# Graph network on one core: gathers that skip the rows of edges outside their group's block

### What is the reference?

```python
edge_index = jnp.stack([src, dst])
h = jnp.maximum(_layernorm(x, axis=-1), 0.0)
x = x + _L0_gnn_ref(h, ...)        # sums of neighbours' rows, batch norm
h = jnp.maximum(_layernorm(x, axis=-1), 0.0)
x = x + _L1_gnn_ref(h, ...)        # the attention, below
h = jnp.maximum(_layernorm(x, axis=-1), 0.0)
x = x + _L2_gnn_ref(h, ...)        # weighted sums of neighbours' rows
h = jnp.maximum(_layernorm(x, axis=-1), 0.0)
x = x + _L3_gnn_ref(h, ...)        # sums of neighbours' rows

def _L1_gnn_ref(x, edge_index, edge_attr, Wq, bq, Wk, bk, Wv, bv, We, Wskip, bskip, gamma, beta):
    q = q_all[dst]
    k = k_all[src] + e
    v = v_all[src] + e
    alpha = (q * k).sum(-1) * scale
    amax = jax.ops.segment_max(alpha, dst, num_segments=N)
    ex = jnp.exp(alpha - amax[dst])
    denom = jax.ops.segment_sum(ex, dst, num_segments=N)
    w = ex / denom[dst]
    agg = jax.ops.segment_sum(v * w[:, None], dst, num_segments=N)
    out = agg + x @ Wskip.T + bskip
```

### What was edited?

The indices of rows whose destination lies outside the group's block become at least 2^20, beyond the table of 6,400 rows. The gathers of the attention carry a bound of 6,399 and are told that an index above it is no error; such a row is then not gathered, and its slot keeps what it held. The first buffer is therefore cleared as a whole ahead of the first gather, where before only one of its columns was set. The work on the indices reads the local destinations, so it and the two steps that follow it are placed one block later.

```diff
+NOWHERE = 1 << 20
...
+            def gather_used(o, p):
+
+                at = bass.IndirectOffsetOnAxis(ap=idx_c[:, p:p + 1], axis=0)
+                return pool.indirect_dma_start(out=o, out_offset=None, in_=table, in_offset=at, bounds_check=ROWS - 1, oob_is_err=False)
+
...
                 for p in range(KN * ST):
                     if p % ST == 0 and p >= 2 * CH:
                         pool.wait_ge(s_use, p // ST - 2 * CH // ST + 1)
-                    gather(slot(p)[:, 0:F], table, idx_c, p).then_inc(s_g[p // ST % 8], 16)
+                    gather_used(slot(p)[:, 0:F], p).then_inc(s_g[p // ST % 8], 16)
...
                 step(v.scalar_tensor_tensor(rows_src[:, of, :], window, float(1 - W1 * P), rows_src[:, of, :], ALU.mult, ALU.add))
+                away = rows_dst[:, of, :]
+                step(ts(away, rows_locb[:, of, :], -0.5 * (P - 1), None, ALU.add))
+                step(tt(away, away, away, ALU.mult))
+                step(ts(away, away, 0.25 * P * P, float(NOWHERE), ALU.is_gt, ALU.mult))
+                step(tt(rows_src[:, of, :], rows_src[:, of, :], away, ALU.max))
                 v.sem_inc(s_srcf, 1)
...
-                    if i == 0 and b in (1, 2):
-                        attention_columns(b - 1)
-                    if i == 3 and 4 <= b < 4 + PG:
-                        copy_columns(b - 4)
+                    if i == 0 and b in (2, 3):
+                        attention_columns(b - 2)
+                    if i == 3 and 5 <= b < 5 + PG:
+                        copy_columns(b - 5)
...
-            for u in range(2):
-                step(v.memset(G_att[u][:, :, F:F + 1], 1.0))
+            step(v.memset(G_att[0], 1.0))
+            step(v.memset(G_att[1][:, :, F:F + 1], 1.0))
...
-                    if u == 7 and 3 <= b < 3 + PG:
-                        turn_columns(b - 3)
+                    if u == 7 and 4 <= b < 4 + PG:
+                        turn_columns(b - 4)
```

### What did one profiled run look like?

The page is one execution under the profiler, slowest core; times in us unless marked ns, Lnnn a source line. Parts: engine busy times, 40 slices in busy tenths (PEclk is TensorE's granted clock), DMA queues, the critical chain, the costliest instruction groups (busy, mean ns, idle before and its releaser), DMA issues.

```text
span 4196.7 us, 81382 instructions
## 1 busy us (share of the span) xinstructions
PE 3566.8 (85%) x29054; PEld 2680.7 (64%) x29054; DVE 2977.6 (71%) x6438; ACT 1893.5 (45%) x4054; POOL 1817.7 (43%) x1858
## 2 busy tenths in 40 slices
PE   1179999859899888988998889988777999959999
PEld 0156666528888788887888888887533444436666
DVE  4699999469888888888888888886428777771111
ACT  0146666546666666666666666665441000010000
POOL 3821100027777777777777777777700000000000
PEclk7589999979999999999999999999998999979999
DMA  6366665468888888888888888887535777725564
GB/s 181 94 242 225 226 215 196 141 192 240 225 227 227 223 223 227 225 228 219 223 227 226 227 222 220 228 230 201 143 131 207 300 298 299 307 110 194 207 209 155
DMA packets 956948, 896.20 MB, mean 214 GB/s; under 512 B 381770, under 2 KB 884960, under 8 KB 936768
## 3 DMA queue, kind: packets, MB, share of 16 engines
q1 hardware_dynamic: 561394, 584.53, 43.5%
q10 hardware_dynamic: 334385, 176.83, 14.3%
q0 software_dynamic: 60768, 129.62, 11.1%
HBM read 598.12 MB, written 304.59 MB: 215 GB/s over the span
## 4 chain that ended last, share of the span: by engine, by line
POOL 38%; PE 37%; issue 13%; DVE 5%; DMA 4%; ACT 3%; DVEq 0%; POOLq 0%; SPq 0%; ACTq 0%
PE psum L1445 35%; POOL H L703 18%; POOL G L703 17%; POOL R L703 2%; ACT H L1758 2%; DVE R L880 2%; DMA G<-gather_table,cols_pc 1%; POOL ACC L703 1%; DVE H L880 1%; DMA H<-gather_table,cols_pc 1%; DMA ACC<-weighted_blocks 1%; DMA R<-weighted_blocks 1%; PE psum L1660 1%; DVE sums_x L880 1%; ACT HT L1758 0%
## 5 line engine op out<-in xcount | busy, mean ns | idle before, releaser
L703 POOL DMA_INDIRECT G<-gather_table,cols_pc x860 | 821.2, 955 | 512.7 <-issue 257.3
L1445 PE MATMUL psum<-R 128*128 128x98 bf16 (+3 forms) x6498 | 876.4, 278 | 82.6 <-DVE R L880 29.7
L703 POOL DMA_INDIRECT H<-gather_table,cols_pc x848 | 808.4, 953 | 258.5 <-issue 255.4
L1758 ACT ACTIVATE HT<-psum 98x512 f32<-98x512 f32 (+2 forms) x1202 | 746.9, 661 | 238.7 <-PE psum L1445 201.1
L1445 PE MATMUL psum<-R,HT 128*128 128x384 bf16 x4018 | 716.3, 327 | 49.8 <-DVEq L1417 49.8
L1445 PEld LDWEIGHTS psum<-R 128*128 128x128 bf16 (+1 forms) x6498 | 585.7, 123 | 251.8 <-issue 56.0
L1445 PE MATMUL psum<-R,ACC 128*98 128x128 bf16 x9408 | 671.5, 219 | 0.0
L1330 DVE CUSTOM_DVE_ANT_0 R<-psum,R,att 128x256 f32<-128x256 f32 x854 | 413.4, 484 | 333.5 <-PE psum L1445 315.8
L1445 PEld LDWEIGHTS psum<-R,ACC 128*98 128x98 bf16 x9408 | 637.1, 124 | 0.0
L1758 ACT ACTIVATE H<-psum 128x512 f32<-128x512 f32 x453 | 269.9, 596 | 725.2 <-PE psum L1637 544.3
L1445 PEld LDWEIGHTS psum<-R,HT 128*128 128x128 bf16 x4018 | 375.9, 98 | 267.0 <-issue 53.9
(11 more groups left out here) (207 smaller groups left out, 3957.8 us busy)
## 6 DMA issues: line engine op xcount, KB each, us to landing
weighted_blocks<-HT ACTq DMA_DIRECT2D x196, 784.0 KB
R<-indow_queries_and_extras SPq DMA_DIRECT2D x854, 96.0 KB
ACC<-weighted_blocks SPq DMA_DIRECT2D x25, 3136.0 KB, 10.2
adjacency_blocks<-HT SPq DMA_DIRECT2D x49, 1568.0 KB, 5.4
R<-weighted_blocks SPq DMA_DIRECT2D x24, 3136.0 KB, 10.1
H<-local_dst_pairs SPq DMA_DIRECT2D x107, 512.0 KB
HT<-adjacency_blocks SPq DMA_DIRECT2D x33, 1568.0 KB, 6.6
R<-attr_parts SPq DMA_DIRECT2D x427, 99.0 KB
```

Of the source, the lines that this page charges most:

```text
L703: return pool.indirect_dma_start(out=o, out_offset=None, in_=rows, in_offset=at)
L1445: return nc.tensor.matmul(o, lhs_t, rhs, start=start, stop=stop)
L1758: return nc.scalar.activation(o, a, f, **kw)
```

### How long did it take before?

| | |
|---|---|
| time, median of 2 runs | 4201.37 us (4201.15 to 4201.59) |
| the profiled execution, its own time | 4198.53 us |
| its span in the profile | 4196.7 us |
| mean granted clock of TensorE | 0.952 of full speed |
| TensorE busy | 3566.8 us (85%) |
| VectorE busy | 2977.6 us (71%) |
| ScalarE busy | 1893.5 us (45%) |
| GpSimd busy | 1817.7 us (43%) |
| GpSimd in the chain that ended last | 38% |

### What was expected?

The prediction took GpSimd's gathers to pace the attention stage, with TensorE and the DMA engines close behind. It summed 4201 - 45 + 30 + 5 to about 4191 us and predicted 4190 us, range 4105 to 4300 us.

### Faster or slower?

Run time went up by 2.3%.

| | before | after |
|---|---|---|
| median time | 4201.37 us (2 runs, 4201.15 to 4201.59) | 4296.14 us (2 runs, 4295.33 to 4296.95) |
| ratio, with its 95% interval | | 1.0226 (1.0196 to 1.0256) |
| span of the profiled execution | 4196.7 us | 4295.4 us |
| mean granted clock of TensorE | 0.952 | 0.947 |
| GpSimd busy | 1817.7 us | 1918.8 us |

What follows compares the result with a forecast made beforehand.

Steps and rivals of the forecast that it cites:

- What bounds the stage: Attention stage, 906 to 3055 us: GpSimd's 1,708 back-to-back gathers set the pace, ahead of TensorE (89% busy) and DMA (82%).
- What the skips save: Attention gathers: 12,374 rows (5.7%) become skips, saving 30 to 60 us, 45 in the sum, at most 91.
- What the bound adds: Every attention gather carries a comparison, perhaps a register: 10 to 30 ns each, 17 to 50 us, 30 in the sum.
- strongest way to the other side: Attention gathers: the checked form takes GpSimd 100 ns more in all 1,708, adding 171 us against 45 saved; about 4330 us.
- What comes ahead of the first gather: Before the first gather: VectorE's passes 5 to 8 us, partly hidden, clearing 1 to 2 us; 5 in the sum.

### Why the kernel became slower, and the prediction wrong

**The cause.** In the attention stage GpSimd issues 1,708 gathers back to back and sets the pace. The bound makes each of them take 997 ns instead of 944, in all of them and not only in the few that have rows to skip; a skipped row gives GpSimd nothing back. 1,708 x 53 ns = 91 us, of 95 us lost; the other parts of the change cost about 8 us. Runs that show it: with the bound kept and nothing skipped the kernel took 4295.3 us and its gathers 997 ns; with the bound taken out and the rest of the change kept, 4208.2 us and 944 ns, so the bound alone is worth 87 us; with every row of every gather skipped, 4292.1 us and still 997 ns. The bound and the request that an index above it is no error came together in every run, so which of the two costs the 53 ns is not shown.

**What bounds the stage: right.** The prediction said that GpSimd paces this stage, with TensorE (89% busy) close behind, and that bytes saved are worth little. The gathers' first-to-last time grew by 92.1 us and their busy time by 92.3; plain gathers of 64 rows, 45 ns shorter each, made the kernel 73 us faster. With 111 of the gathers' 112 MB gone the kernel still took 4292 us. So TensorE lies at least 73 us behind GpSimd; how far, no run shows.

**What the skips save: wrong, 0 in place of 45 us.** The prediction took 944 ns x 97 gathers' worth of rows = 91 us as the upper bound, granted a fixed part, and put 45 us. Two things were wrong in it. The fixed part is nearly all: 64 rows fewer in the instruction take 45 ns off, so a row costs 0.70 ns, and even if the 12,374 rows had left the instructions altogether it would have been 12,374 x 0.70 ns = 9 us. And they don't leave it: a row that is skipped by its index costs GpSimd what a gathered one costs (997 ns with none skipped, 997 ns with all 128). The bytes fit this: of each skipped row 4 of 512 bytes are still moved (6.29 MB less for 12,374 rows, 111.06 MB less for all 218,624), in an unchanged number of packets, so a transfer stays for each row. What GpSimd does within the 997 ns is not shown. The term is 0 in place of 45 us. The rows read before could not give a cost for each row, since every gather of the attention had 128; the prediction filled the gap with a guess that favoured the change.

The Trainium skill, "Perfetto Trace Analysis", section "DMA Instruction — SWDGE (GPSIMD)", says that what the profile shows for such an instruction ends when the last GpSimd processor has generated its descriptors, not when the data has moved. The traces agree: taking away 99% of the gathers' bytes leaves the interval at 997 ns. The Trainium skill, "DMA: Bandwidth & Descriptors", section "Anatomy of one DMA — SWDGE (gpsimd) path", says that one can emit many descriptors before their incremental cost shows. The traces agree, with 45 ns for 64 rows; by this sentence the saving would have stood near zero in the sum.

**What the bound adds: right in kind, a third of its size.** The prediction assumed 10 to 30 ns for each gather and put 30 us; it is 53 ns and 91 us, the largest miss of the sum. In gathers of 64 rows the bound adds 39 ns, so by a straight line about half of the 53 ns goes with the number of rows. The prediction's own strongest way to the other side named this mechanism, a dearer instruction in all 1,708 gathers, at 100 ns; half of that happened, and its time of 4330 us was too high by 34 us.

**What comes ahead of the first gather: a little more than thought, as nothing was hidden.** VectorE's four added passes for each half of the indices and the clearing of the first buffer were put at 5 us in the sum, with part of the passes hidden beside a TensorE that is 98% busy. With plain gathers and the rest of the change kept, the kernel took 8 us more, and in the changed kernel the first gather came 9.3 us later. VectorE's timeline just ahead of it, before and then after (start us, us, line, operation):

```profile
904.73 0.51 DVE L1268 MEMSET sums_x<- 128x539 f32 x1
```

```profile
911.22 0.51 DVE L1279 MEMSET sums_x<- 128x539 f32 x1
912.25 1.91 DVE L1280 MEMSET G<- 128x2224 f32 x1 [0.53 <-DVE sums_x L1279]
914.25 0.07 DVE L1281 MEMSET H<- 128x16 f32 x1
```

At that point the kernel is already 6.5 us late, and the clearing with its wait brings most of the rest. The kernel with plain gathers of 64 rows has the clearing but not the passes, and its first gather is 2.9 us later than before. The 6.5 us arise early, where the four new passes stand in VectorE's order:

```profile
248.11 0.63 DVE L889 TENSOR_SCALAR ACC<-loc_b 128x896 f32<-128x896 bf16 x1
248.77 1.09 DVE L886 TENSOR_TENSOR ACC<-ACC 128x896 f32<-128x896 f32 x1
249.89 0.63 DVE L889 TENSOR_SCALAR ACC<-ACC 128x896 f32<-128x896 f32 x1
250.56 1.09 DVE L886 TENSOR_TENSOR ACC<-ACC 128x896 f32<-128x896 f32 x1
```

They take 3.4 us for each half, 6.9 us for both, about what the lateness is; the two passes with two inputs take 1.09 us each, where the prediction had 0.63 for all. The 98% were read from 400 to 500 us, and the passes run at 248 to 268 us. There VectorE is the busier engine. The windows of that stretch, before and then after (us, busy of TensorE, its weight loads, VectorE, ScalarE and GpSimd, TensorE's granted clock, DMA share, GB/s):

```profile
240.00:270.00 30.00, 25.89 (x245) 17.42 (x243) 28.38 (x26) 13.69 (x17) 0.00 (x0) 0.93 0.46 174
```

```profile
240.00:270.00 30.00, 18.34 (x146) 11.89 (x147) 28.39 (x30) 8.13 (x10) 0.00 (x0) 0.77 0.38 148
```

VectorE is busy for 28.4 of the 30 us in both, and TensorE does 146 matmuls in place of 245. The chain of waits of the kernel after runs through the new passes (start us, us, what; one pass of each half):

```profile
248.77 1.10 DVE ACC L886
...
264.68 1.10 DVE ACC L886
```

So VectorE paces this stretch, and the passes were not hidden. The change also moved this work one block later and so altered its order; no run takes the passes out and leaves the order, so their share is read from the traces and not shown by an experiment.

**The sum put right.** 4201 - 0 + 91 + 9 - 3 = 4298 us, measured 4296; the 3 us are the shorter stretch behind the last gather. The forecast was about 4191 us, a slight gain. Of the 105 us to the measured time the bound's size is 61, the saving that wasn't there 45; either alone would have turned the gain into a loss. The range (4105 to 4300) held the time by 4 us, and only because it was made wide for the case of dearer gathers: that was luck, not a mechanism foreseen at its size.

### What carries over to other kernels?

Where GpSimd's issue of gathers sets the pace, its cost is counted nearly by instructions alone (some 854 of 944 ns, by an estimate, without any row), and rows or bytes saved inside an instruction are not time saved: ask how many instructions disappear, and price an option like a bound at its cost times all the instructions that carry it, against the few that use it. A gather with every row skipped took GpSimd as long as a full one, so skipping could pay only where the transfer is the limit, which no run here tests. Before a saving is put at a share of an instruction's time, find two sizes of that instruction in the trace, or keep the term near zero.

### What did the runs show of the hardware that was not expected?

- GpSimd's time for an indirect gather of rows of 512 bytes: 944 ns for 128 rows, 899 ns for 64, with a steady 0.30 us between two of them. With a bound: 997 ns and 938 ns.
- The bounded gather took 997 ns with no row beyond the bound, with 5.7% and with all of them.
- A skipped row still moved 4 bytes in place of 512, and the queue's packets stayed at 60768 with every row skipped.
- A gather whose 128 rows were all skipped still took 4.0 to 5.5 us to landing in the pieces of the chain shown; full ones took 5.3 us before the change and 4.0 us after it.
